# Projection weights in sixteen parts, another order of the outer products, rows normalized in place

## The diff under test

The weights of a head group are loaded in 16 transfers of 1024 columns, issued one at a time after GpSimd's sums (`next_piece`), instead of three. The outer products run in another order. The quarter that product 4 completes stays in SBUF (`ct`, and `uld` for its last four tiles), is normalized in place, and is stored while products 4 and 5 run; its partner in the same rows goes out from `h11` alone at the end, and `h12` is gone. GpSimd normalizes and stores the `h11` and `h22` halves in the last product; ScalarE normalizes only tiles in SBUF.

The diff, cut to its core:

```diff
@@ -38,12 +38,14 @@
-OUTER_P = (0, 1, 5, 2, 4, 6, 3)
-OUTER_W = (0, 2, 5, 1, 4, 3, 6)
-OUTER_ADD = ((), ("u1",), ("u1",), ("u2",), ("u3", "u2"), ("c12p",), ("u3",))
-OUTER_TO = (("u1",), ("h11",), ("u2",), ("u3",), ("h22", "c12p"), ("h12",), ())
-OUTER_END = {1: (0, 0), 4: (1, 1), 5: (0, 1), 6: (1, 0)}
+OUTER_P = (0, 1, 5, 4, 6, 2, 3)
+OUTER_W = (0, 2, 5, 4, 3, 1, 6)
+OUTER_ADD = ((), ("u1",), ("u1",), ("u2",), ("v",), ("v", "u2"), ("u3",))
+OUTER_TO = (("u1",), ("h11",), ("u2",), ("v",), (), ("h22", "u3"), ())
+OUTER_END = {1: (0, 0), 4: (0, 1), 5: (1, 1), 6: (1, 0)}
+ROWS = (4, 6)
@@ -104,7 +119,7 @@
     tbd = dram("tbd", [7, 7, 128, 16, 512], F8)
-    acc = {n: dram(n, [2, 4, 128, 1024], F32) for n in ("u1", "u2", "u3", "c12p", "h11", "h12", "h22")}
+    acc = {n: dram(n, [2, 4, 128, 1024], F32) for n in ("u1", "u2", "u3", "v", "h11", "h22")}
@@ -460,33 +486,31 @@
+            def load_to(end):
+                nonlocal n_load
+                while n_load < min(112, end):
+                    load_tile(n_load)
+                    n_load += 1
...
-                nonlocal n_load
                 r = RESULTS[i]
...
                     e.dma_start(acc[name][r["nt"], r["j"], :, cols], ct[:, slot, :]).then_inc(ct_out[slot], 16)
-                while n_load < 112 and n_load <= i + 4:
-                    load_tile(n_load)
-                    n_load += 1
-            def load_hl(i):
-                e.dma_start(hl[:, i, :], acc["h22"][i // 4, i % 4, :, :]).then_inc(hl_in[i], 16)
-            def store_y(i):
-                nt, j = i // 4, i % 4
-                row = slice(1024 + i * 128, 1024 + (i + 1) * 128)
-                e.wait_ge(y_made, i + 1)
-                for k in range(16):
-                    r = RESULTS[96 + k]
-                    if (r["nt"], r["j"]) == (nt, j):
-                        slot = r["slots"][0]
-                        e.dma_start(y_h[row, r["dn"] * 512:(r["dn"] + 1) * 512], ct[:, slot, :]
-                                    ).then_inc(ct_out[slot], 16)
-                e.dma_start(y_h[row, 1024:2048], hl[:, i, :]).then_inc(hl_out, 16)
+                load_to(82 if 78 <= i < 80 else i + 5)
+            def store_y(o, i):
+                th, dh = OUTER_END[o]
+                row = slice(th * 1024 + i * 128, th * 1024 + (i + 1) * 128)
+                e.wait_ge(y_made, (0 if o == 4 else 8) + i + 1)
+                for r in row_tiles(o, i):
+                    lo = dh * 1024 + r["dn"] * 512
+                    slot = r["slots"][0]
+                    e.dma_start(y_h[row, lo:lo + 512], result_place(slot)).then_inc(ct_out[slot], 16)
@@ -510,6 +534,10 @@
                         load_p(o + 1, "a11")
+                        if o == 5:
+                            for i in range(4, 8):
+                                store_y(4, i)
+                            load_to(84)
                     elif k == 1:
@@ -525,6 +553,9 @@
                             store_tile(16 * o + i)
+                        if o == 4 and k == 6:
+                            for i in range(4):
+                                store_y(4, i)
@@ -721,19 +742,14 @@
-            def block_y(i):
-                nt, j = i // 4, i % 4
-                n = 8 + i
-                e.wait_ge(hl_in[i], 16)
-                e.wait_ge(st_inv, 2 + i)
-                for k in range(16):
-                    r = RESULTS[96 + k]
-                    if (r["nt"], r["j"]) == (nt, j):
-                        t = ct[:, r["slots"][0], :]
-                        e.activation(t, t, AF.Identity, bias=fin[:, 2, n:n + 1], scale=fin[:, 1, n:n + 1])
-                e.activation(hl[:, i, :], hl[:, i, :], AF.Identity, bias=fin[:, 2, n:n + 1],
-                             scale=fin[:, 1, n:n + 1]).then_inc(y_made, 1)
+            def block_y(o, i, step):
+                n = OUTER_END[o][0] * 8 + i
+                e.wait_ge(st_inv, step)
+                for r in row_tiles(o, i):
+                    t = result_place(r["slots"][0])
+                    y = e.activation(t, t, AF.Identity, bias=fin[:, 2, n:n + 1], scale=fin[:, 1, n:n + 1])
+                y.then_inc(y_made, 1)
@@ -758,11 +772,16 @@
                     e.activation(r13[:, j, :], pb[j][:, :], AF.Copy).then_inc(r_ev, 1)
+                if o == 4:
+                    for h in range(2):
+                        deviation(4 * h, 4 * h + 4, h + 1)
+                        for i in range(4 * h, 4 * h + 4):
+                            block_y(4, i, h + 1)
             for i in range(8):
-                deviation(8 + i, 9 + i, 2 + i)
+                deviation(8 + i, 9 + i, 3 + i)
                 if i > 0:
-                    block_y(i - 1)
-            block_y(7)
+                    block_y(6, i - 1, 2 + i)
+            block_y(6, 7, 10)
@@ -833,11 +852,11 @@
                     if t == 0 and hg > 0 and i == 0:
-                        e.wait_ge(q_in[hg % 2], 16 * (hg // 2 + hg % 2))
+                        e.wait_ge(q_in[hg % 2], 64 * (hg // 2 + hg % 2))
                     if t == 0 and hg > 0 and i == 2:
-                        e.wait_ge(k_in[hg % 2], 16 * (hg // 2 + hg % 2))
+                        e.wait_ge(k_in[hg % 2], 64 * (hg // 2 + hg % 2))
                     if t == 0 and hg > 0 and i == 4:
-                        e.wait_ge(vb_in[hg % 2], 16 * (hg // 2 + hg % 2))
+                        e.wait_ge(vb_in[hg % 2], 128 * (hg // 2 + hg % 2))
                     if hg == 0 and t > 1 and i == 0:
@@ -1330,35 +1349,53 @@
                 e.wait_ge(p_out[i], 16 * 32)
             for o in range(7):
-                if o == 6:
-                    aggregate(0, 8)
                 s3(o)
-                if o == 6:
-                    scale_rows(0, 8, 1)
                 for k in range(4):
                     result(16 * o + k)
...
                     result(16 * o + k)
                     if o == 6 and k >= 9:
-                        scale_rows(k - 1, k, k - 7)
+                        scale_rows(k - 1, k, k - 6)
                     if o == 6 and k >= 8:
                         aggregate(k, k + 1)
+                if o == 4:
+                    aggregate(0, 4)
                 if o < 6:
                     s1(o + 1)
+                if o == 4:
+                    scale_rows(0, 4, 1)
                 for k in range(12, 16):
                     result(16 * o + k)
                     if o == 6:
-                        scale_rows(k - 1, k, k - 7)
+                        scale_rows(k - 1, k, k - 6)
                         aggregate(k, k + 1)
+                if o == 4:
+                    aggregate(4, 8)
+                    scale_rows(4, 8, 2)
                 if o < 6:
                     s2(o + 1)
-            scale_rows(15, 16, 9)
+            scale_rows(15, 16, 10)
         def gpsimd_program(e):
-            def load_part(hg, lo, hi, done):
-                e.dma_start(wset[hg % 2][:, lo:hi], wa_h[hg, :, lo:hi]).then_inc(done, 16)
+            def load_piece(n):
+                hg, i = 1 + n // 16, n % 16
+                done = (q_in, k_in, vb_in, vb_in)[i // 4][hg % 2]
+                if hg >= 2:
+                    e.wait_ge(pa_mm, 32 * (hg - 1))
+                e.dma_start(wset[hg % 2][:, 1024 * i:1024 * (i + 1)], wa_h[hg, :, 1024 * i:1024 * (i + 1)]
+                            ).then_inc(done, 16)
+            n_piece = 0
+            def next_piece(q):
+                nonlocal n_piece
+                if n_piece < 112 and q >= 16 * (n_piece // 16):
+                    load_piece(n_piece)
+                    n_piece += 1
             def load_x(t):
@@ -1367,24 +1404,27 @@
             e.wait_ge(vb_cast, 4)
-            load_part(1, 0, 4096, q_in[1])
-            load_part(1, 4096, 8192, k_in[1])
-            load_part(1, 8192, 16384, vb_in[1])
-            def outer_sums(unit):
+            for _ in range(16):
+                next_piece(0)
+            def outer_sums(unit, q):
...
                 e.tensor_tensor(b[:, 4, :], b[:, 1, :], b[:, 0, :], op=ALU.subtract, saturate=False).then_inc(wd_sum, 1)
+                next_piece(q)
                 e.wait_ge(wd_sgn, 4 * unit + 4)
...
                 e.tensor_tensor(b[:, 5, :], b[:, 3, :], b[:, 4, :], op=ALU.subtract, saturate=False).then_inc(wd_sum, 1)
+                next_piece(q)
                 e.tensor_tensor(b[:, 1, :], b[:, 3, :], b[:, 1, :], op=ALU.subtract, saturate=False).then_inc(wd_sum, 1)
+                next_piece(q)
                 e.wait_ge(wd_sum, n + 2)
...
-            def inner_sums(k):
+                next_piece(q)
+            def inner_sums(k, q):
@@ -1394,23 +1434,19 @@
                 e.tensor_tensor(ts[:, 0, :, :], b12, b11, op=ALU.subtract, saturate=False).then_inc(wd_sum, 1)
+                next_piece(q)
                 e.wait_ge(wd_sum, n + 1)
...
                                 ).then_inc(wd_sum, 1)
+                next_piece(q)
                 e.tensor_tensor(b12, b22, b12, op=ALU.subtract, saturate=False).then_inc(wd_sum, 1)
```

(143 more changed lines are left out.)

## The program it belongs to

```python
q, k, v = x @ Wq, x @ Wk, x @ Wv
beta = sigmoid(x @ Wb)
# scan over chunks, per head, with u = beta * v
o = tril(q @ k.T) @ u + state @ q ;  state += outer(u, k)
x = layernorm(x + o @ Wo)
xq = activation_quant(rms_norm(x))          # 8 bit, per token
p = silu(xq @ sign(W_g).T) * (xq @ sign(W_u).T)
y = layernorm(x + p @ sign(W_d).T)
```

## The kernel as it stood

| | before |
|---|---|
| time, median of 3 runs | 3763.02 us (3761.01 to 3997.41) |
| the profiled execution | 3764.15 us |
| its span, slowest core | 3762.6 us (cores 3734.3 to 3762.6) |
| TensorE busy | 3460.8 us (92%) |
| VectorE / ScalarE / GpSimd busy | 1646.6 / 1070.2 / 1288.5 us |
| HBM read / written by the core | 496.17 / 181.40 MB |
| chain that ended last | PE 71%, DMA 10%, SyncE's queue 8%, GpSimd 5%, issue 3% |

### Its profile

How to read it: one execution, slowest core, us unless ns; L and a number is a source line. 1 busy time by engine, 2 the same in 40 slices (tenths; PEclk the granted TensorE clock), 3 DMA queues, 4 the chain that set the end, 5 groups by cost and what they waited for, 6 DMA issues and landing times.

```text
span 3762.6 us, 49445 instructions; the slowest of 8 cores (3734.3 to 3762.6 us)
## 1 busy us (share of the span) xinstructions
PE 3460.8 (92%) x16960; PEld 1606.4 (43%) x16960; DVE 1646.6 (44%) x2374; ACT 1070.2 (28%) x1479; POOL 1288.5 (34%) x518
## 2 busy tenths in 40 slices
PE   6868979779899998999999999999999989999893
PEld 3334434334344443444444444444444434444341
DVE  2111111111113668555555555555555434545664
ACT  2212313223222444333333333333333200000002
POOL 1666758568650005333333333333333200000002
PEclk9889999889999999999999999999999999999997
DMA  9666574765556552444433443334333578879999
GB/s 267 158 130 160 151 156 140 180 149 167 130 124 175 179 180 77 134 125 129 124 123 120 128 126 127 124 128 129 124 129 124 169 250 253 274 252 297 286 283 310
DMA packets 307395, 638.87 MB, mean 170 GB/s; under 512 B 17744, under 2 KB 192336, under 8 KB 287056
## 3 DMA queue, kind: packets, MB, share of 16 engines
q1 hardware_dynamic: 298752, 575.80, 48.8%
q0 software_dynamic: 7200, 58.72, 8.1%
q10 hardware_dynamic: 1200, 1.18, 0.1%
HBM read 496.17 MB, written 181.40 MB: 180 GB/s over the span
## 4 chain that ended last, share of the span: by engine, by line
PE 71%; DMA 10%; SPq 8%; POOL 5%; issue 3%; DVE 1%; DVEq 1%; ACT 1%; POOLq 0%; ACTq 0%
PE pb L976 40%; PE pb L1027 13%; SPq L348 6%; PE pb L855 6%; PE pb L918 6%; PE pb L860 5%; DMA wds<-wd 2%; POOL ts L1402 2%; DMA y<-hrow 2%; DMA tbd<-tb 2%; POOL ts L1396 1%; POOL ts L1398 1%; DMA vbs<-wa 1%; DMA uld<-u 1%; DMA pod<-pp 1%
## 5 line engine op out<-in xcount | busy, mean ns | idle before, releaser
L976 PE MATMUL pb<-xo,ao 128*128 128x512 f16 x4096 | 927.7, 379 | 7.1 <-DVE cc L1186 3.0
L976 PE MATMUL pb<-xt,ao 128*128 128x512 f16 x3072 | 707.7, 380 | 9.0 <-DVE xt L1159 9.0
L1027 PE MATMUL pb<-wb,pa 128*128 128x512 fp8e4 x3136 | 683.4, 381 | 27.3 <-DMA pa<-pod 12.6
L976 PEld LDWEIGHTS pb<-xo,ao 128*128 128x128 bf16 x4096 | 400.8, 98 | 492.9 <-issue 12.2
L855 PE MATMUL pb<-x_fm,wset 128*128 128x512 bf16 x2048 | 478.2, 389 | 53.6 <-DVE u_tok L1074 32.6
L684 ACT ACTIVATE rr<-pb 128x512 f32<-128x512 f32 x384 | 229.2, 597 | 944.8 <-PE pb L976 921.5
L1027 PEld LDWEIGHTS pb<-wb,pa 128*128 128x128 f16 x3136 | 307.8, 98 | 402.9 <-issue 37.6
L860 PE MATMUL pb<-wset,x_fm 128*128 128x512 bf16 x2048 | 466.1, 384 | 2.2 <-DVE wset L1084 2.2
L976 PEld LDWEIGHTS pb<-xt,ao 128*128 128x128 bf16 x3072 | 300.9, 98 | 373.3 <-issue 13.1
L1434 POOL TENSOR_TENSOR ao<-ao 128x1024 bf16<-128x1024 bf16 x64 | 136.1, 2127 | 732.2 <-ACT ao L655 732.2
L855 PEld LDWEIGHTS pb<-x_fm,wset 128*128 128x128 bf16 x2048 | 200.1, 100 | 287.2 <-issue 77.9
(11 more groups left out here) (118 smaller groups left out, 3288.8 us busy)
## 6 DMA issues: line engine op xcount, KB each, us to landing
stg<-wgu SPq DMA_DIRECT2D x256, 512.0 KB, 4.1
wds<-wd SPq DMA_DIRECT2D x128, 512.0 KB, 6.4
pod<-pp SPq DMA_DIRECT2D x63, 896.0 KB, 4.8
pa<-pod SPq DMA_DIRECT2D x26, 2048.0 KB, 12.7
wb<-tbd SPq DMA_DIRECT2D x49, 1024.0 KB, 9.0
tbd<-tb SPq DMA_DIRECT2D x64, 448.0 KB, 7.5
uld<-u SPq DMA_DIRECT2D x96, 256.0 KB, 10.4
tbd<-ts SPq DMA_DIRECT2D x48, 448.0 KB, 7.0
```

The costliest lines, as they stand in the source:

```text
L976: mm = e.matmul(pb[4 * (g % 2) + bank][:, :], ao[u % 2][:, wk, kt * 128:(kt + 1) * 128], x[:, kt, :], start=start and kt == 0, stop=kt == ...
L1027: mm = e.matmul(pb[bank + j][:, :], pblk[:, kt, j * 128:(j + 1) * 128], wblk[:, kt, :], start=not more and kt == 0, stop=kt == 15, skip_gr ...
```

## Forecast, written ahead of the run

The prediction took TensorE, starved by waits, to pace the projection stage and transfers to set the end. From 3763 us it subtracted 105 and 20, with 0 for the products, giving 3638 us, range 3595 to 3695.

## Measured

New time over old: 0.9864, so faster.

The changed kernel takes 3711 to 3715 us where the kernel before takes 3761 to 3772: a ratio of 0.9864, 95% interval 0.9843 to 0.9886, so 1.4% faster.

What follows compares the result with a forecast made beforehand.

Steps and rivals of the forecast that it cites:

- where the stall comes from: Projection stage: weight transfers hold SyncE's store, ScalarE can't reuse the sign buffer, TensorE starves; 173.6 us in 13 waits.
- the term of 105 us: Projection stage, first 1190 us: spreading the weight parts removes about 60% of TensorE's 173.6 us of waits, 105 us.
- the forecast share: Projection stage: about 60% of TensorE's 173.6 us of waits taken as removed.
- The prediction's own way to no gain: Projection stage: eight parts still make a 4 MB burst, stalls only move; about 3740 us; within 2% had chance 0.11.
- 20 us at the end: Last 73 us, set by transfers: 8.4 MB leave the tail, 27 us at 305 GB/s, counted as 20.
- 0 us for the products: Seven outer products: TensorE work unchanged, new row stores cost a few us of queue at most, left at 0.

## Review

### Why the prediction was right in direction and wrong in size

**The main cause of the measured 1.4%.** The weight transfers of the projection stage meet the stores of the ternary sums; ScalarE waits for the stores, TensorE for ScalarE. The change took away only a third of what this costs. With the transfers of head groups 2 to 7 left out the last projection started at 1006.5 us (mean of cores), against 1162.3 before and 1113.4 after. So the transfers cost 156 us before and 107 after, and the change gained 49 us there. The gain is from spreading the parts: with all 16 issued at once at the old moment, the last projection started at 1156 us on cores 0 to 3, against 1163 before and 1114 after. The new order of the outer products gained nothing in sum: with it alone, the time was 1.0001 of that before (0.9986 to 1.0016).

**Right: where the stall comes from.** The prediction read it from SyncE's store held for 27.61 us behind three weight transfers, and from the sign buffer that ScalarE could not reuse. Without the transfers TensorE's three waits (for ScalarE's state copy, VectorE's masked scores and its gated values, mean of cores) fell from 158.9 us before to 18.6. One row was misread on the way: the stretch from 850 to 990 us, taken as one without a transfer, has three issued at 966.51 us. Up to 965 us TensorE was busy for 115.00 of 115 us, and the stall came after the stretch, where from 990 to 1010 us it worked for 6.06 of 20. That bears the cause out.

**Wrong: the term of 105 us.** The prediction took 60% of the slowest core's 173.6 us as removed, on the ground that most of the parts would go out before a pair's stores begin. That was the step that failed: about half of the parts, 46 to 48 of 96 on every core, went out while the stores of a pair were being issued. The three waits fell by 58 us of 158.9 (37%), and the stage by 49 us. GpSimd runs from the last long sum of one pair straight into the short sums of the next, at 2.5 us each with a part behind each, just while SyncE stores the pair: five parts went out from 920.37 to 930.55 us, the stores from 920.51 to 939 us. The same parts, two after each long sum and none after short ones, so that 24 of the 96 met stores, brought the last projection to 1075.1 us and the kernel to 0.9788. With none after the fourth long sum either, so that none of the 96 met stores, it came to 1049.9 us and 0.9711, which is 3646 to 3648 us, near the 3638 us that was forecast for the change. The stage had fallen by 112 us there. So the forecast share fits parts that keep clear of the stores, and half of this change's parts don't. (The change makes 16 parts of the three transfers of a head group together, not of each.)

The prediction's own way to no gain, that a burst of parts only moves the stalls and the time is about 3740 us, was half true: most stalls are 3 to 13 us in place of 13 to 27, and there are more of them (19 in place of 13, mean of cores). The measured time lies between that and the forecast.

**Right: 20 us at the end.** The prediction took 8.4 MB out of the tail. There the core's DMA engines moved 18.73 MB before (core 0) and 10.08 MB after (core 6), 8.65 MB less, and the time after the last matmul fell from 60.2 to 38.3 us, by 21.9. With the new order alone it was 38.1, so it is the order that does it.

**Wrong: 0 us for the products.** The prediction left the early row stores at "a few us of queue" and counted 0. The down projection's matmuls took 18.2 us longer (14.0 with the new order alone). 14.4 us of it is where the late results of the heavy product, the one with two added loads and two stores for each tile, hold up the next: stalls of 14.5 and 0.6 us in the last two products before, of 29.5 after. The stores of early rows were moved into that very product, and its loads must wait for places that those stores free. SyncE's queue falls behind, sends 9.4 MB of weights and blocks within 5 us, and a partial sum issued behind them lands 40.7 us after its issue; VectorE waited 35.0 us for it. Cutting the early stores to an eighth of their bytes took 6 to 10 us off the last product. The other 3.8 us are in the first product (114.5 to 118.3) and no more than the spread between executions (113.9 to 118.3 in five kernels with the same down projection).

**The sum.** Forecast 105 + 20 + 0 = 125 us; measured 49 + 22 - 18 = 53 us as a mean of the cores.

### What to carry to other kernels

Cutting a large transfer into parts helps only as far as the parts run when nothing urgent does: ask at which moment of the period the issuing engine reaches its issue points, and what the other queue is storing just then. Small size without spreading gave at most 7 us here, spreading at least 42, and better moments 63 more. Bytes taken out of a busy tail are not won until one has looked at how busy the stretch is into which they move, and at who waits for the buffers that they hold.

### What the runs showed of the hardware

- Parts do not make the weights cheaper for the DMA engines. From 0 to 1000 us the software queue moved 33.56 MB both times, at 21.0% of 16 engines before (core 0) and 23.8% after (core 6):

```profile
q0 software_dynamic: 3312, 33.56, 21.0%
```

```profile
q0 software_dynamic: 16416, 33.56, 23.8%
```

- Those casting transfers are slow for their bytes. In the burst of before, 4.03 MB written took 92.4% of 29 us on 16 engines, which is 150 GB/s of busy time; from 850 to 950 us, without them, SyncE's queue moved 15.60 MB in 50.3% of 100 us, or 310 GB/s. The weights are read as fp32 and written as bf16, so twice the bytes are read. Whether this or the cast makes the difference, no run shows.

```profile
q1 hardware_dynamic: 16656, 15.60, 50.3%
```

- Two queues that both have work got about the same number of packets through, though the sizes differ: 357 and 370 in 22 us with packets of 9.4 and 0.5 KB on average, 723 and 723 in 10 us with 1.8 and 0.5 KB.
- Stalls cost TensorE its waits, and matmuls at the lower clock behind them. The granted clock in these traces has two levels, 2.4 and 1.2 GHz, and after a stall some matmuls run at the lower one: behind the wait that ends at 942.51 us (core 6, after) the granted clock is 0.50 from 942 to 945 us, and 4 projection matmuls take 1.91 us where 16 took 3.62 us before the wait. Up to the start of the last projection, the times of TensorE add up as follows (us, means of the cores; a matmul at the lower clock is counted as taking twice its time, so half of that time is lost).

```
                                 before   after   long sums   clear of   no
                                                  only        stores     transfers
idle, in gaps over 1 us           167.3   109.3     76.0        56.1       27.3
lost at the lower clock            20.5    28.6     24.0        18.1        5.9
the rest                          974.5   975.5    975.1       975.7      973.3
start of the last projection     1162.3  1113.4   1075.1      1049.9     1006.5
```

The rest is the same within 3 us in all five kernels (the third and fourth issue the parts after the long sums alone, and with none after the last long sum). The change took 58 us off the gaps but put 8 us on at the lower clock, since its stalls are shorter but more, which is why 58 us fewer of waits gave 49. Leaving the transfers out took 140 us off the gaps and 15 off the time lost at the lower clock, together 155 of the 156.
